# Expert outputs scaled on ScalarE, wide final sums, and another order of attention steps

### Which function is being tuned?

```python
xn = layernorm(x)
# attention: 16 heads of 8, 4 groups of keys and values, rope, causal
scores = where(causal, einsum('bhtd,bhsd->bhts', q, k) / sqrt(8), -inf)
attn = einsum('bhts,bhsd->bhtd', softmax(scores), v)
# experts: 8, the best 2 of them for each row
topv, topi = top_k(xn @ Wg.T, 2)
w = softmax(topv)                      # the two shares of a row
h = silu(xn @ W1[e].T + b1[e]) * (xn @ W2[e].T + b2[e])
eo = h @ W3[e].T + b3[e]
out = x + (attn @ Wo + bo) + sum over the chosen e of w[e] * eo[e]
```

### What was edited?

The row of a token that travels to its expert gets one more column, the token's share (half the softmax weight; the other half of the factor comes from `h`). ScalarE multiplies with it while it copies an expert's output from PSUM. VectorE then sums with plain additions, 512 columns each, 8 of them in place of 32 scaled ones of 128 columns. Each share must be known before the first scatter, so the shares are computed at units 13 to 17 of the first score loop and not at 27 to 31, and the routing starts one unit later. In the second half of each group, the steps with a diagonal now come first (as steps 3 to 5), the full ones after them. The places of weighted sums, of expert tiles and of the final sums in the pairs are changed accordingly.

```diff
@@ -79,13 +79,13 @@
     [(0, 0, 512)],
     [(1, 128, 384), (3, 384, 128)],
     [(2, 256, 256)],
+    [(4, 512, 512)],
+    [(5, 640, 384), (7, 896, 128)],
+    [(6, 768, 256)],
     [(0, 512, 512)],
     [(1, 512, 512)],
     [(2, 512, 512)],
     [(3, 512, 512)],
-    [(4, 512, 512)],
-    [(5, 640, 384), (7, 896, 128)],
-    [(6, 768, 256)],
 ]
 P_UNITS = []
@@ -132,14 +132,14 @@
 BATCHES = TILES // BATCH
 assert BATCHES * BATCH == TILES
 W_RING, X_RING, Y_RING, H_RING = 5, 4, 4, 3
-ROW = D + 1
-
-
-
-PV_AT = {0: 8, 1: 9, 3: 0, 5: 1, 6: 2, 8: 3, 10: 4, 12: 5, 14: 6, 16: 7}
-VISIT_AT = {1: (4, 7, 9, 11, 15, 17)}
+ROW = D + 2
+
+
+
+PV_AT = {1: 9, 3: 0, 5: 1, 6: 2, 8: 3, 10: 4, 11: 5, 13: 6, 15: 7, 17: 8}
+VISIT_AT = {1: (4, 7, 9, 12, 14, 16)}
 for _n in range(2, 7):
-    VISIT_AT[_n] = (2, 4, 7, 9, 11, 15, 17)
+    VISIT_AT[_n] = (2, 4, 7, 9, 12, 14, 16)
 FIRST_ROWS_AT = PAIRS + 2
 MAX_AT, OUT_AT = 13, {4: 1, 9: 0}
 LAST_WORK = {7: [("turn", 0, 0)], 9: [("turn", 0, 1)], 11: [("project", 0, 0), ("project", 0, 1)],
@@ -154,8 +154,10 @@
     for q in range(LAST_AT + 2):
         n, p = divmod(q, PAIRS)
         w = work.setdefault(q, [])
-        if p in PV_AT and (n if p > 1 else n - 1) in range(NG):
-            w.append(("pv", n if p > 1 else n - 1, PV_AT[p]))
+        if p in PV_AT and p > 1 and n < NG:
+            w.append(("pv", n, PV_AT[p]))
+        if p in PV_AT and p <= 1 and n - 1 in range(NG - 1) or q == LAST_AT:
+            w.append(("pv", n - 1, STEPS - 1))
         if n < NG and p in VISIT_AT.get(n, ()):
             j = visits
             visits += 1
@@ -207,7 +209,7 @@
 GATE_STEPS, ROUTE_STEPS, SHARE_STEPS = 9, 9, 5
-TAKE_V_AT, ROUTE_PE_AT, ROUTE_AT, SHARES_AT = 9, 7, 17, 27
+TAKE_V_AT, ROUTE_PE_AT, ROUTE_AT, SHARES_AT = 9, 7, 18, 13
 Q1_MAKE_AT, Q1_ROPE_AT, Q1_PART_AT = {2: 0, 7: 1}, {4: 0, 9: 1}, {10: 0, 12: 1, 14: 2}
 PICKS = 2 * len(PRODUCTS) * (HPG // 2 + 1)
@@ -217,7 +219,7 @@
 TURN_COMB_AT, MAKE_BIAS_AT = {1: (2, 3)}, {2: (0,), 3: (1,), 4: (2, 3)}
 BIAS_BANK = (5, 6, 7, 5)
-SUM_AT = {LAST_AT - PAIRS + 8 + _i: _i for _i in range(8)}
+SUM_AT = {LAST_AT - PAIRS + 9 + _i: _i for _i in range(4)}
 def blocks_of(part):
@@ -377,6 +379,7 @@
         bias_made = sem("bias_made")
         biased = sem("biased")
         renamed = sem("renamed")
+        shared = sem("shared")
         own = sem("own")
         stack_loaded = [sem(f"stack_loaded{i}") for i in range(SLOTS)]
@@ -498,7 +501,7 @@
                         sp.dma_start(k_dram[i].rearrange("g d b c t -> (b c) (g d) t"), k_part[:, other, :])\
                             .then_inc(k_stored, 16)
-            sp.wait_ge(blanked, 2)
+            sp.wait_ge(blanked, 3)
             for i in range(Y_RING):
                 n = (TILES - 1 - i) // Y_RING + 1
                 sp.dma_start(x_dram.rearrange("(i p) c -> p i c", p=P)[:, i:TILES:Y_RING, :],
@@ -602,24 +605,25 @@
             def scatter_outputs(j):
                 pool.wait_ge(y_copied, j + 1)
-                rows = xg[:, j // BATCH % X_RING, j % BATCH, D:ROW].bitcast(I32)
+                rows = xg[:, j // BATCH % X_RING, j % BATCH, D:D + 1].bitcast(I32)
                 pool.indirect_dma_start(y_dram, bass.IndirectOffsetOnAxis(ap=rows, axis=0), y[:, j % Y_RING, :], None)\
                     .then_inc(y_stored[j % Y_RING], 16)
             def name_rows(k, b):
-                return pool.iota(xn[:, TB * b:TB * (b + 1), D:ROW].rearrange("p i o -> p (i o)").bitcast(I32), [[P, TB]],
+                tokens = slice(TB * b, TB * (b + 1))
+                pool.tensor_copy(xn[:, tokens, D + 1:ROW].rearrange("p i o -> p (i o)"), share[:, k, tokens]).then_inc(renamed, 1)
+                return pool.iota(xn[:, tokens, D:D + 1].rearrange("p i o -> p (i o)").bitcast(I32), [[P, TB]],
                                  base=(k * B + b) * T, channel_multiplier=1)
             pool.memset(blank[:, :, 0:D], 0.0).then_inc(blanked, 1)
-            pool.iota(blank[:, :, D:ROW].rearrange("p i o -> p (i o)").bitcast(I32), [[P, Y_RING]], base=TRASH,
+            pool.memset(blank[:, :, D + 1:ROW], 0.0).then_inc(blanked, 1)
+            pool.iota(blank[:, :, D:D + 1].rearrange("p i o -> p (i o)").bitcast(I32), [[P, Y_RING]], base=TRASH,
                       channel_multiplier=1).then_inc(blanked, 1)
             pool.memset(vt[:, :, :, :], 0.0).then_inc(cleared, 1)
             pool.wait_ge(cleared, 1)
             pool.memset(vt[:, :, :, DH:DH + 1], 1.0).then_inc(cleared, 1)
-            for b in range(B):
-                name_rows(0, b).then_inc(renamed, 1)
             pool.memset(ones[:, :], 1.0)
             pool.iota(hundreds[:, :], [[P, NTB]], base=0, channel_multiplier=0, allow_small_or_imprecise_dtypes=True)
             pool.iota(tile_no[:, :], [[1, TILES]], base=0, channel_multiplier=0, allow_small_or_imprecise_dtypes=True)
@@ -666,15 +670,18 @@
             pool.wait_ge(rows_placed, 1)
             pool.wait_ge(xn_done, 2)
             pool.wait_ge(xn_on_act, 2)
-            pool.wait_ge(blanked, 2 + 16 * Y_RING)
-            pool.wait_ge(renamed, B)
+            pool.wait_ge(blanked, 3 + 16 * Y_RING)
+            pool.wait_ge(shared, 1)
+            for b in range(B):
+                name_rows(0, b).then_inc(renamed, 1)
+            pool.wait_ge(renamed, 2 * B)
             def scatter_next():
                 k, i = divmod(placed[0], SCATTERS)
                 if k and i % TB == 0:
                     pool.wait_ge(scattered[0][i // TB], 16 * TB)
                     name_rows(1, i // TB).then_inc(renamed, 1)
-                    pool.wait_ge(renamed, B + i // TB + 1)
+                    pool.wait_ge(renamed, 2 * (B + i // TB + 1))
                 scatter_rows(k, i)
                 placed[0] += 1
@@ -735,7 +742,8 @@
                 act.wait_ge(down_made, j + 1)
                 if j >= Y_RING:
                     act.wait_ge(y_stored[j % Y_RING], 16 * (j // Y_RING))
-                nc.scalar.copy(y[:, j % Y_RING, :], down_bank[:, 0:D]).then_inc(y_copied, 1)
+                nc.scalar.activation(y[:, j % Y_RING, :], down_bank[:, 0:D], ACT.Copy,
+                                     scale=xg[:, j // BATCH % X_RING, j % BATCH, D + 1:ROW]).then_inc(y_copied, 1)
             act.dma_start(cn[:, 0:CONST_FIRST], const[:, 0:CONST_FIRST]).then_inc(ident_loaded, 16)
@@ -805,7 +813,6 @@
                         expert_tanh(j)
                     elif kind == "down":
                         take_outputs(j)
-            copy_outputs(NG - 1, 1)
         @block.vector
@@ -905,15 +912,14 @@
                 if i == 0:
                     dve.wait_ge(biased, 4)
-                if i % 4 == 0:
-                    dve.wait_ge(y_loaded[i // 4], 32)
+                if i % 2 == 0:
+                    dve.wait_ge(y_loaded[i // 2], 32)
+                dst = acc[:, 4 * i:4 * i + 4, :].rearrange("p i c -> p (i c)")
                 for k in range(2):
                     if k:
                         dve.wait_ge(summed, 2 * i + 1)
-                    for t in (2 * i, 2 * i + 1):
-                        ins = dve.scalar_tensor_tensor(out=acc[:, t, :], in0=y_all[k][:, t, :], scalar=share[:, k, t:t + 1],
-                                                       in1=acc[:, t, :], op0=ALU.mult, op1=ALU.add)
-                    ins.then_inc(summed, 1)
+                    dve.tensor_tensor(dst, dst, y_all[k][:, 4 * i:4 * i + 4, :].rearrange("p i c -> p (i c)"), ALU.add)\
+                        .then_inc(summed, 1)
             def turn_taken(what):
@@ -927,7 +933,7 @@
                 _, b, i, *part = what
                 lo, hi = blocks_of(part)
                 src = ring_take(what)[:, P * lo:P * hi]
-                dve.wait_ge(summed, 8 * b + 8)
+                dve.wait_ge(summed, 4 * b + 2 * i + 2)
                 dst = acc[:, TB * b + 4 * i + lo:TB * b + 4 * i + hi, :].rearrange("p i c -> p (i c)")
                 dve.tensor_tensor(dst, dst, src, ALU.add).then_inc(r_free, 1)
@@ -1081,7 +1087,7 @@
                     return own_step(dve.tensor_tensor(gcol[:, 1, :], gcol[:, 3, :], gcol[:, 0, :], ALU.mult))
                 if u == 4:
                     dve.wait_ge(ones_placed, 1)
-                    dve.tensor_scalar(share[:, :, :], gcol[:, 0:2, :], 0.5, None, ALU.mult)
+                    dve.tensor_scalar(share[:, :, :], gcol[:, 0:2, :], 0.5, None, ALU.mult).then_inc(shared, 1)
                     dve.tensor_tensor(gtmp[:, 0], first_one, col(0), ALU.mult)
                     return own_step(dve.tensor_tensor(gtmp[:, 4], second_one, col(1), ALU.mult))
                 dve.tensor_tensor(comb[:, :, :].rearrange("p e i -> p i e"), gtmp[:, 0], gtmp[:, 4], ALU.add)\
```

### Where does the old version spend its time?

How to read it: one execution, slowest core, us unless ns; L and a number is a source line. 1 busy time by engine, 2 the same in 40 slices (tenths; PEclk the granted TensorE clock), 3 DMA queues, 4 the chain that set the end, 5 groups by cost and what they waited for, 6 DMA issues and landing times.

```text
span 369.3 us, 7819 instructions
## 1 busy us (share of the span) xinstructions
PE 299.5 (81%) x2315; PEld 146.2 (40%) x2315; DVE 291.3 (79%) x972; ACT 225.3 (61%) x499; POOL 180.8 (49%) x282
## 2 busy tenths in 40 slices
PE   0895434988755998999899989998999899978874
PEld 0461201642111344555445535553555355522422
DVE  3787899767786789888998897989888988840682
ACT  1563001135474587688867877887788587878751
POOL 9100317515773234376648664756585468555020
PEclk9985555559986799899999998999999899999989
DMA  8997321500152604163425441634364233001721
GB/s 251 235 167 206 97 76 51 160 24 14 59 161 77 189 1 116 53 180 96 136 68 175 122 131 54 187 103 121 100 185 121 61 118 100 18 18 51 194 74 39
DMA packets 39008, 40.54 MB, mean 110 GB/s; under 512 B 4949, under 2 KB 29013, under 8 KB 38839
## 3 DMA queue, kind: packets, MB, share of 16 engines
q1 hardware_dynamic: 36455, 35.29, 36.4%
q0 software_dynamic: 2272, 4.67, 3.8%
q10 hardware_dynamic: 240, 0.08, 0.2%
HBM read 27.61 MB, written 12.23 MB: 108 GB/s over the span
## 4 chain that ended last, share of the span: by engine, by line
PE 57%; DVE 21%; ACT 8%; issue 8%; DMA 4%; POOL 1%; SPq 1%; POOLq 0%; DVEq 0%; ACTq 0%
PE bank L1271 12%; PE bank L1294 11%; PE bank L1233 9%; PE bank L1206 8%; ACT pt L711 6%; DVE junk L840 4%; PE bank L1312 4%; DVE mx_a L843 4%; PE bank L1335 2%; DVE xs L914 2%; PE bank L1281 2%; PE bank L1374 2%; DMA y_second<-outputs_by_token 1%; DVE pt L840 1%; DMA xs<-in_x 1%
## 5 line engine op out<-in xcount | busy, mean ns | idle before, releaser
L711 ACT ACTIVATE pt<-bank 128x512 f32<-128x512 f32 x288 | 156.0, 596 | 68.3 <-PE bank L1233 57.0
L840 DVE CUSTOM_DVE_ANT_0 junk<-bank,cn 128x128 f32<-128x128 f32 (+2 forms) x224 | 97.4, 486 | 15.5 <-PE bank L1206 14.5
L843 DVE TENSOR_REDUCE mx_a<-bank 128x1 f32<-128x512 f32 x128 | 82.6, 681 | 7.5 <-PE bank L1206 6.6
L1271 PE MATMUL bank<-pt,vt 128*32 128x512 f32 (+3 forms) x768 | 84.6, 530 | 2.7 <-ACT o_t L715 1.9
L582 POOL TENSOR_SCALAR_AFFINE_SELECT pt<-pt 128x512 f32<-128x512 f32 x64 | 40.5, 644 | 85.1 <-ACT pt L711 84.5
L1206 PE MATMUL bank<-ks,qs 48*128 48x512 bf16 (+3 forms) x384 | 62.7, 367 | 20.6 <-DVE mx_a L843 14.0
L1233 PE MATMUL bank<-qs,ks 51*128 51x512 bf16 (+3 forms) x336 | 51.7, 347 | 18.1 <-ACT pt L711 17.6
L1294 PE MATMUL bank<-xg_t,w_up 128*128 128x128 f32 x312 | 46.6, 294 | 0.0
L592 POOL TENSOR_TENSOR h_part<-th,wv 128x256 f32<-128x256 f32 x39 | 28.2, 723 | 36.2 <-ACT th L730 35.9
L1233 PEld LDWEIGHTS bank<-qs,ks 51*128 51x128 bf16 x336 | 13.0, 95 | 80.2 <-ACT pt L711 64.7
L1294 PEld LDWEIGHTS bank<-xg_t,w_up 128*128 128x128 f32 x312 | 39.2, 197 | 10.8 <-issue 10.8
(11 more groups left out here) (143 smaller groups left out, 309.0 us busy)
## 6 DMA issues: line engine op xcount, KB each, us to landing
w_up<-in_wa SPq DMA_DIRECT2D x39, 258.0 KB, 2.6
w_down<-in_wd SPq DMA_DIRECT2D x39, 128.0 KB, 2.6
q_rows<-q_part SPq DMA_DIRECT2D x12, 256.0 KB, 7.9
qs<-q_rows SPq DMA_DIRECT2D x14, 192.0 KB
xg<-rows_by_expert SPq DMA_DIRECT2D x13, 193.5 KB, 3.4
rows_by_expert<-blank SPq DMA_DIRECT2D x3, 645.0 KB, 17.6
cn<-in_const SPq DMA_DIRECT2D x1, 1796.0 KB, 11.1
ks<-k_rows SPq DMA_DIRECT2D x14, 96.0 KB
```

The lines of the kernel that those rows point to most:

```text
L711: nc.scalar.activation(pt[:, g % 4, at:at + 512], p_bank(n, u)[:, :], ACT.Exp).then_inc(exp_done, 1)
L840: ins = dve.tensor_tensor_reduce(left[:, c:c + w], src, cnc("mask")[:, 512 - w:512], 1.0, MASKED, ALU.add, ALU.max, dst)
L843: ins = dve.tensor_reduce(dst, src, AX_X, ALU.max)
L1271: mm = pe.matmul(o_bank[32 * h:32 * (h + 1), t0 - 512 * x:t0 - 512 * x + w], vt[:, n, j, :], pt[:, (n * STEPS + s) % 4, at:at + w], start= ...
```

### How long did it take before?

| | before |
|---|---|
| median of 3 runs | 370.86 us (369.5 to 372.87) |
| the profiled execution: its own time | 370.98 us |
| the profiled execution: its span | 369.3 us |
| TensorE (PE) busy | 299.5 us (81%) |
| VectorE (DVE) busy | 291.3 us (79%) |
| ScalarE (ACT) busy | 225.3 us (61%) |
| GpSimd (POOL) busy | 180.8 us (49%) |
| chain that ended last, from 335 us on: the sums at L914 | 20.9% |
| the same stretch: loads of y_second | 15.2% |
| the same stretch: masks at L582 | 5.3% |
| TensorE's wait for the mask before the last weighted sum | 0.55 us |

### What did the forecast say?

The prediction took the chain of waits through VectorE to bound the last stretch; 370.86 - 2.3 (hold-ups) - 0.3 (earlier outputs) + 0.5 (masks) = 368.8 us, with a range of 365.8 to 371.8.

### Did it help?

Run time went up by 2.9%.

The changed kernel takes 382.28 us (median of 4 runs, 379.26 to 385.7); the kernel before took 370.18 us (median of 4, 368.53 to 372.87). The ratio is 1.029, with a 95% interval of 1.019 to 1.039: about 3% slower, where half a per cent less was forecast. A ratio compares undisturbed runs alone, so it can differ a little from the quotient of the medians.

The account below looks back on a forecast made before the run.

Parts of the forecast that it names:

- The step that failed: Last stretch: the last expert tile comes one pair earlier, so outputs should be back before they are summed; 0.3 us gained.
- The strongest way to a slower kernel: Masks behind the scatters hold TensorE by 3 us, 39 scaled copies cost 4.1 us: 375.4 us; slower by over 1%, chance 0.10.
- The end of the kernel: Last stretch, through VectorE: wide sums end one hold-up of TensorE and ScalarE and part of another, 2.3 us; earlier outputs, 0.3.
- A wide addition: VectorE's final sums: a 512-column addition takes 0.64 us, eight about 5.1 us where 16 narrow pairs take 9.8.
- The masks among the scatters: First group, GpSimd: diagonal masks come late among scatters 1.26 us apart; 0.5 us lost, since TensorE waits for ScalarE anyway.
- The scaled copy: ScalarE's copy of an expert output may cost more than the plain 267 ns; idle time in the middle absorbs it, nothing counted.
- the forecast's other case: In the slower-kernel case, each scaled copy on ScalarE costs 371 ns, 39 times 0.104 = 4.1 us, with ScalarE on the path.
- The later start of the scatters: The scatters start later, which falls into GpSimd's idle time; no cost counted.

### Why was the prediction wrong?

The forecast was 368.8 us, half a per cent faster, and the kernel became 3% slower, at 382.28 us.

**The main cause.** The change moved one expert tile of each group from pair 15 to pair 14. In SyncE's program the tile's weight loads then stand ahead of the loads of the row maxima, and they wait for a down projection that TensorE makes in that same pair. The loads of the maxima, which every group's first scores need, began 1.9 to 4.7 us after the maxima were ready at the end of groups 1 to 5, where it had been 0.04 us at most. TensorE's matmuls waited 10.2 us for them in place of 0.7; of this, 8.5 us fell to the groups with the held loads, where there had been none. The last group so started 12.4 us later. The granted clock was lower as well, 0.95 from 130 to 345 us in place of 0.98, but it is not needed for the loss: with the tile alone moved it was 1.00. With only the order of the two in SyncE's program turned round, the changed kernel took 366.57 us, a ratio to the kernel before of 0.998 in place of 1.029. With only the tile moved to pair 14, the old kernel took 377.81 us, a ratio of 1.032.

**The step that failed** is the sentence that the last expert tile comes one pair earlier and so saves 0.3 us. It took the places of the tiles as a matter of when outputs are back. It did not follow them into the program of SyncE, an engine that counts no busy time and stood on no large row of the page. The loads of the maxima had little slack to lose: before the change there was already one wait of 0.7 us for them, and after it a delay of 1.94 us gave a wait of 0.66 us, one of 4.65 us a wait of 3.24. In place of 0.3 us gained, one tile a pair earlier cost 3.2% when nothing else was changed. What the sentence says of the outputs did come: VectorE's wait of 1.62 us for them is gone.

**The strongest way to a slower kernel** was put down as masks and dear copies, at 375.4 us. The direction came, by neither of these: the waits for masks in the first group were 2.75 us, but the same kernel with only the loads of the maxima put first, which has 1.5 us of them in its trace, was no slower than the kernel before, and the dear copies, put in with the wide sums alone, cost nothing.

**The end of the kernel** was forecast 2.6 us shorter: narrow sums held the copy of the turned heads, and TensorE waited 1.66 us behind it. That wait is gone, and the stretch from the last group's first scores to the last addition became 1.7 us shorter with the whole change, 2.2 us with SyncE's order mended as well (332.02 to 363.85 us), and 2.5 us with only the travelling shares, scaled copies and wide sums put into the kernel before (331.93 to 363.48 us). In the whole change about 7 us of this stretch ran at half clock, in the kernel before about 3. The mechanism was right and its size nearly so; in the timed runs the gain does not show (a ratio of 1.001 with these parts alone). A wide addition took 0.69 us and not 0.64, because the forecast halved a merged pair of 1.28 us.

**The masks among the scatters** were rightly placed but sized too low: 0.5 us was counted, and TensorE waited 0.91 and 1.84 us, 2.75 in sum. The last piece of the row maxima began 1.5 us later (at 111.30 and not at 109.76 us), and TensorE turned to the scores of the next group 1.0 us later (120.54 and not 119.53); the rest went into idle time. TensorE also spent about 17 us at half clock there, in the kernel before about 14, so not all of the delay is shown to be the masks'. The new order of the steps, put alone into the kernel before, costs 1.0% (0.5 to 1.6%) by timed runs. For that the forecast had no more than the 0.5 us, and the traces do not place it.

**The scaled copy** took 371 ns in place of 267, as the forecast's other case had it, and cost no time: with only the travelling shares, scaled copies and wide sums the ratio was 1.001 (0.997 to 1.006). ScalarE's idle time took the 4 us, as was said. The later start of the scatters cost nothing to be seen either.

### What carries over to other kernels?

When a table that places work is changed, read what it does in every engine's program, the one that only issues DMAs above all: its loads go out in the order written, and a load that waits for a late producer holds every load behind it. Put a load whose data is needed first, and whose own wait ends first, ahead of a prefetch that has pairs of slack. In the trace, look at the time from the producer's last instruction to the load's first one, group by group: 0.03 us says that the queue stood ready, 2 us and more that it was held.

### What was not expected of the hardware?

The granted clock fell to half for some microseconds at a time, and the length of TensorE's stops does not say when. After the stop of 3.24 us in the changed kernel it was 0.56 and 0.65 over the next 9 us, and the same pair of 512-column score matmuls took 0.61 us and not 0.39. It fell after stops of 1.66, 1.54 and 1.42 us of this kernel as well. With the tile alone at pair 14 it stayed at 1.00 through five stops of 1.02 to 2.33 us, and in the kernel before it fell at 220 us, where TensorE had stood for no more than 0.7 us at a time since 205 us. Stretches of the kernel before, of the changed kernel and of the one with the tile at pair 14, in this order (the granted clock is the third figure from the end):

```profile
218.00:226.00 8.00, 6.87 (x45) 2.89 (x45) 6.20 (x15) 4.69 (x10) 2.81 (x4) 0.79 0.27 78
309.00:317.00 8.00, 6.98 (x44) 3.73 (x42) 4.55 (x22) 4.37 (x10) 1.64 (x2) 0.57 0.19 60
188.00:202.00 14.00, 11.26 (x113) 5.87 (x110) 10.02 (x40) 10.03 (x25) 8.57 (x12) 1.00 0.48 139
```

What decides was not tested, and one trace of each kernel is too little to tell.

In the two kernels whose tiles stand at pairs 12, 14 and 16 (the changed one, and it with the loads of the maxima put first), the second subtraction of the maxima, two tiles of 32x128 on VectorE, took 0.70 to 0.83 us in five of the six groups, and there each time a GpSimd multiplication of 0.72 to 0.80 us (L597) had begun just before it. Without one it took 0.28 to 0.36 us. In the kernel before the subtraction took 0.28 us, but in four groups the cast behind it took 0.54 us in place of 0.21, beside a mask on GpSimd. From the start of the subtraction to the end of the cast the change costs 0.47 us in group 6, on the way to the last group's maxima (1.10 in place of 0.63 us), and about 0.15 us in groups 1, 2 and 4. That may be part of why the last group waited 1.5 us for its maxima even with the loads put first.
